# Expert tiles over two load queues and sixteen buffers, with padding rows and tables made in the last turns

## The edit

Stage 3 loads even tiles on SP's queue and odd tiles on ScalarE's, eight tiles ahead there, into 16 buffers (8 before). Padding, tables and the two halves of the bias are made in turns B + 1 and B + 2 of stage 2. As one sequence is still to be sent when padding is written, each region gets four blocks of 128 padding rows in place of one, all on SP's queue, and the last send waits until they have landed. The bias step of `fuse` comes first in place of last.

```diff
-REGION = B * S + P
+REGION = B * S + 4 * P
...
+                def pads():
+                    sp.wait_ge(pad_done, 1)
+                    sp.dma_start(rows[NE * REGION:NE * REGION + P, :], pad).then_inc(padded, 16)
+                    sp.wait_ge(ends_done, 1)
+                    for e in range(NE):
+                        end = sp.value_load(ends_i[0:1, e:e + 1], min_val=0, max_val=NE * REGION - 4 * P)
+                        sp.dma_start(rows[bass.ds(end, 4 * P), :].rearrange("(c p) d -> p c d", p=P), pad[:, None, :].to_broadcast([P, 4, ROW]))\
+                            .then_inc(padded, 16)
...
+                    if isinstance(i, int) and i == B + 1:     # SP's turn, after residual()
+                        pads()
+                        bias_rows()
...
                 def send(o):
+                    if isinstance(o, int) and o == B - 1:
+                        pool.wait_ge(padded, 16 * (NE + 1))
...
                         place(i, o)                           # VectorE's turn
+                        if isinstance(i, int) and i == B + 1:
+                            region_ends()
+                            bias_halves()
+                        if isinstance(i, int) and i == B + 2:
+                            tables()
...
-            DEPTH = 8
+            DEPTH, AHEAD = 16, 8
...
+            def load(eng, t):
+                first = eng.value_load(place_i[t:t + 1, 0:1], min_val=0, max_val=NE * REGION)
+                later(eng, out_sent[t % DEPTH], 16 * (t // DEPTH))
+                eng.dma_start(tile[:, t % DEPTH, :], rows[bass.ds(first, P), :]).then_inc(tile_in[t % DEPTH], 16)
...
             @block.sync
             def _(sp):
-                for t in range(TILES):
-                    later(sp, out_sent[t % DEPTH], 16 * (t // DEPTH))
-                    first = sp.value_load(place_i[t:t + 1, 0:1], min_val=0, max_val=NE * REGION)
-                    sp.dma_start(tile[:, t % DEPTH, :], rows[bass.ds(first, P), :]).then_inc(tile_in[t % DEPTH], 16)
+                for t in range(0, TILES, 2):
+                    load(sp, t)
...
             @block.scalar
             def _(act):
+                for t in range(1, AHEAD, 2):
+                    load(act, t)
                 for t in range(TILES):
                     act.wait_ge(x_ps, t + 1)
                     later(act, out_ps, t - 3)
                     nc.scalar.activation(x_hi[:, t % 4, :, :], ...).then_inc(hi_done, 1)
+                    if t % 2 and t + AHEAD < TILES:
+                        load(act, t + AHEAD)
```

More of the change, by code:

```diff
@@ L93, in build @@
         region = sb("region", [P, NE])
+        place_i = sb("place_i", [P, 1], I32)
+        column_i = sb("column_i", [P, 1], I32)
+        ot0 = sb("ot_hi", [P, 8, SP], F32R)
         banks = ctx.enter_context(nc.psum_tensor("banks", [P, 8, 512], F32))
@@ L325, in build @@
             ot_f = sb2("ot_f", [P, 2, QM])
-            ot = (sb2("ot_hi", [P, 8, SP], F32R), sb2("ot_lo", [P, 8, SP], F32R))
+            ot = (ot0, sb2("ot_lo", [P, 8, SP], F32R))
             pt_hi = sb2("pt_hi", [P, SP], F32R)
@@ L403, in build @@
             moe = [[columns(t, "p a b -> p (a b)") for t in x] for x in (wq, wo)]
+            bias_half = [columns(ot[1], "p a b -> p (a b)")[0:NE, k * D:(k + 1) * D] for k in range(2)]
+            bias = columns(ot[0], "p a b -> p (a b)")[0:2, 0:NE * D]
+            bias_split, bias_in = sem2("bias_split"), sem2("bias_in")
+            pad = columns(h_in, "p c d -> p (c d)")[:, 0:ROW]
+            pad_id = sb2("pad_id", [P, 1])
+            number = sb2("number", [P, 1])
+            ends = sb2("ends", [P, NE])
+            ends_i = sb2("ends_i", [P, NE], I32)
+            held = sb2("held", [P, NE])
+            upto = sb2("upto", [P, NE, NE])
+            until = sb2("until", [P, NE])
+            passed = sb2("passed", [P, NE])
+            expert = sb2("expert", [P, 1])
+            since = sb2("since", [P, 1])
+            pad_done, ends_done, padded, numbers_done = sem2("pad_done"), sem2("ends_done"), sem2("padded"), sem2("numbers_done")
             ew_in, other_in = [sem2(f"ew_in{k}") for k in range(2)], sem2("other_in")
@@ L452, in residual, with bias_rows @@
                     sp.dma_start(h_out[0:CH[2][1], 2, :], h2[0:CH[2][1], 2, :]).then_inc(hres_in, 16)
+                def pads():
[6 more added lines that the diff above has]
+                            .then_inc(padded, 16)
+                def bias_rows():
+                    sp.wait_ge(bias_split, 1)
+                    for half_ in range(2):
+                        for e in range(NE):
+                            sp.dma_start(bias[half_:half_ + 1, e * D:(e + 1) * D].bitcast(F32), bias_half[half_][e:e + 1, :].bitcast(F32)).then_inc(bias_in, 16)
                 def turn(i, L, E, A, F, R, O):
@@ L467, in turn @@
                         load(h, i, h_in_dma)
+                    if isinstance(i, int) and i == B + 1:
+                        pads()
+                        bias_rows()
                 load(h_in, 0, hin_in)
                 turns(sp, turn)
+                sp.wait_ge(bias_in, 16 * 2 * NE)
                 sp.wait_ge(sent, 48 * B)
@@ L574, in turn @@
                         mask(i + 1, 0)
+                nc.gpsimd.iota(number[:, :], [[1, 1]], base=0, channel_multiplier=1, allow_small_or_imprecise_dtypes=True).then_inc(numbers_done, 1)
                 nc.gpsimd.iota(token[:, :], [[P, 3]], base=0, channel_multiplier=1, allow_small_or_imprecise_dtypes=True).then_inc(numbered, 1)
@@ L653, in fuse_high @@
                         return
-                    e, kd = n // 2, n % 2
+                    e, kd = (n - 1) // 2, (n - 1) % 2
                     if n == 0:
@@ L659, in fuse_high @@
                         act.dma_start(ow, w["ow"]).then_inc(other_in, 16)
+                        act.dma_start(ebT, w["ebT"]).then_inc(other_in, 16)
+                        act.dma_start(ob, w["ob"]).then_inc(other_in, 16)
                         for k in range(2):
                             act.dma_start(ewT[k], w["ewT"][k]).then_inc(ew_in[k], 16)
-                        act.dma_start(ebT, w["ebT"]).then_inc(other_in, 16)
-                        act.dma_start(ob, w["ob"]).then_inc(other_in, 16)
-                    if n < 2 * NE:
+                    else:
                         act.wait_ge(fuse_ps, n + 1)
@@ L817, in fuse_low @@
                         return
-                    e, kd = n // 2, n % 2
-                    if n < 2 * NE:
-                        dve.wait_ge(fuse_hi, n + 1)
+                    e, kd = (n - 1) // 2, (n - 1) % 2
+                    if n == 0:
+                        dve.wait_ge(fuse_ps, 1)
+                        nc.vector.tensor_tensor(moe_b[:, :], S_BANK[0][0:NE, 0:D], ob, ALU.add).then_inc(fuse_saved, 1)
+                    else:
+                        dve.wait_ge(fuse_hi, n)
                         nc.vector.tensor_tensor(moe[1][kd][:, e * D:(e + 1) * D], S_BANK[n % 2][:, 0:D],
@@ L822, in fuse_low, with bias_halves @@
                                                 moe[0][kd][:, e * D:(e + 1) * D].bitcast(F32), ALU.subtract).then_inc(fuse_saved, 1)
-                    else:
-                        dve.wait_ge(fuse_ps, n + 1)
-                        nc.vector.tensor_tensor(moe_b[:, :], S_BANK[n % 2][0:NE, 0:D], ob, ALU.add).then_inc(fuse_saved, 1)
+                def bias_halves():
+                    full(dve, "at1", B)
+                    dve.wait_ge(fuse_saved, 1)
+                    nc.vector.tensor_copy(bias_half[0], moe_b[:, :])
+                    dve.drain()
+                    nc.vector.tensor_tensor(bias_half[1], moe_b[:, :], bias_half[0].bitcast(F32), ALU.subtract).then_inc(bias_split, 1)
@@ new lines, in region_ends, with tables @@
+                def region_ends():
+                    nc.vector.memset(pad, 0.0)
+                    nc.vector.memset(pad_id[:, :], float(1 << 24))
+                    nc.vector.tensor_scalar(ends[:, :], region[:, :], 1.0, None, ALU.add)
+                    dve.drain()
+                    nc.vector.tensor_copy(pad[:, 2 * D:2 * D + 1].bitcast(U32), pad_id[:, :]).then_inc(pad_done, 1)
+                    nc.vector.tensor_copy(ends_i[:, :], ends[:, :]).then_inc(ends_done, 1)
+                def tables():
+                    nc.vector.tensor_scalar(ends[:, :], region[:, :], 1.0, None, ALU.add)
+                    nc.vector.tensor_scalar(held[:, :], iota8[:, :], float(-REGION), 63.5, ALU.mult, ALU.add)
+                    nc.vector.tensor_tensor(upto[:, :, :], iota8[:, None, :].to_broadcast([P, NE, NE]), iota8[:, :, None].to_broadcast([P, NE, NE]), ALU.is_le)
+                    dve.drain()
+                    nc.vector.tensor_tensor(held[:, :], held[:, :], ends[:, :], ALU.add)
+                    dve.drain()
+                    nc.vector.tensor_scalar(held[:, :], held[:, :], 1.0 / P, None, ALU.mult)
+                    dve.drain()
```

(94 more changed lines are left out.)

## The computation

```python
logits = xt @ gate_w + gate_b
idx = jnp.argmax(logits, axis=-1)
all_out = jnp.einsum('td,edh->teh', xt, expert_w) + expert_b[None]
onehot = jax.nn.one_hot(idx, expert_w.shape[0], dtype=x.dtype)
sel = jnp.einsum('te,teh->th', onehot, all_out)
out = sel @ out_w + out_b        # and h = h + out
```

## Baseline

| what | value |
|---|---|
| median of three executions | 2775.31 us (2773.3 to 2783.78) |
| profiled execution | 2779.89 us, span of the core 2778.0 us |
| TensorE (PE) busy over the span | 2602.9 us, 94% |
| last send of rows starts on GpSimd (POOL) | 2591.5 us |
| stage 3 begins | 2599.35 us |
| first padding write, first tile load | 2600.43 us, 2610.72 us |
| first, last scatter of a tile starts | 2620.60 us, 2769.03 us |

### Its profile

How to read it: one execution, slowest core, us unless ns; L and a number is a source line. 1 busy time by engine, 2 the same in 40 slices (tenths; PEclk the granted TensorE clock), 3 DMA queues, 4 the chain that set the end, 5 groups by cost and what they waited for, 6 DMA issues and landing times. The chain is left out here.

```text
span 2778.0 us, 64121 instructions
## 1 busy us (share of the span) xinstructions
PE 2602.9 (94%) x23750; PEld 2128.0 (77%) x23750; DVE 1700.6 (61%) x3804; ACT 1205.7 (43%) x2423; POOL 1068.3 (38%) x1321
## 2 busy tenths in 40 slices
PE   7838999999999999999999999999999999978687
PEld 7827788888888888877788888888888888766465
DVE  4525566666666666666666666666666666654343
ACT  3325544444444444444554444444444444421111
POOL 3044344344443333444444333434443443421244
PEclk9969999999999999999999999999999999999687
DMA  8510000000000000000000000000000000011465
GB/s 272 170 47 5 13 18 19 15 20 20 20 20 20 20 20 20 20 20 20 20 20 20 16 20 16 20 20 20 16 20 13 20 20 17 18 48 53 127 196 151
DMA packets 73884, 114.87 MB, mean 41 GB/s; under 512 B 14781, under 2 KB 47304, under 8 KB 73808
## 3 DMA queue, kind: packets, MB, share of 16 engines
q1 hardware_dynamic: 47920, 68.31, 8.6%
q0 software_dynamic: 16288, 33.28, 3.4%
q10 hardware_dynamic: 9600, 12.24, 1.4%
HBM read 69.02 MB, written 36.79 MB: 38 GB/s over the span
## 5 line engine op out<-in xcount | busy, mean ns | idle before, releaser
L500 POOL TENSOR_TENSOR probs<-probs,tri 128x512 f32<-128x512 f32 x256 | 326.1, 1274 | 538.4 <-ACT probs L609 538.3
L867 DVE RECIPROCAL den<-banks 128x256 f32<-128x256 f32 (+1 forms) x288 | 480.8, 1669 | 20.4 <-PE banks L1162 20.3
L607 ACT ACTIVATE probs<-banks 128x768 f32<-128x768 f32 x256 | 206.4, 806 | 164.0 <-PE banks L1162 103.0
L527 POOL TENSOR_TENSOR ot_lo<-ot_f,ot_hi 128x256 fp32r<-128x256 f32 x256 | 174.2, 686 | 265.1 <-ACT ot_hi L616 264.4
L897 DVE TENSOR_TENSOR rs_sb<-banks,tri 128x512 f32<-128x512 f32 x256 | 162.0, 685 | 174.4 <-PE banks L1178 174.4
L1135 PE MATMUL banks<-qt,kt 64*128 64x256 f32 (+1 forms) x2048 | 236.5, 349 | 3.2 <-ACT probs L607 2.1
L1135 PEld LDWEIGHTS banks<-qt,kt 64*128 64x128 f32 x2048 | 176.0, 185 | 65.2 <-issue 40.1
L1162 PE MATMUL banks<-probs,v 128*64 128x256 f32 (+1 forms) x2048 | 219.8, 335 | 4.0 <-POOL probs L500 4.0
L609 ACT ACTIVATE probs<-probs 128x768 f32<-128x768 f32 x256 | 215.9, 844 | 7.5
L1162 PE MATMUL banks<-probs,ones 128*64 128x256 f32 (+1 forms) x2048 | 209.9, 326 | 0.0
L620 ACT ACTIVATE qt<-banks 128x274 f32<-128x274 f32 x256 | 101.7, 397 | 230.8 <-PE banks L1101 230.8
(11 more groups left out here) (307 smaller groups left out, 6935.8 us busy)
## 6 DMA issues: line engine op xcount, KB each, us to landing
tile<-rows SPq DMA_DIRECT2D x76, 258.0 KB, 3.0
patch<-patches SPq DMA_DIRECT2D x49, 384.0 KB, 4.2
row<-h SPq DMA_DIRECT2D x32, 256.0 KB
h_img<-emb ACTq DMA_DIRECT2D x49, 128.0 KB, 3.2
h_in<-h_img SPq DMA_DIRECT2D x32, 128.0 KB
h<-h_img SPq DMA_DIRECT2D x32, 128.0 KB
qt<-w_ewT ACTq DMA_DIRECT2D x8, 512.0 KB, 3.9
h_in<-h_img SPq DMA_DIRECT2D x32, 68.0 KB
```

Source lines behind the costliest of these rows:

```text
L500: nc.gpsimd.tensor_tensor(diag, diag, tri[:, None, None, :].to_broadcast([P, 2, 2, P]), ALU.mult).then_inc(prob_done, 1)
L527: nc.gpsimd.tensor_tensor(ot[1][:, u, 0:QM], ot_f[:, k % 2, :], ot[0][:, u, 0:QM].bitcast(F32), ALU.subtract)\
L607: nc.scalar.activation(probs[:, u % 2, :, :], banks[:, 0:2, 0:SW], ACT.Tanh, scale=HD ** -0.5 / CAP).then_inc(cap_done, 1)
L867: nc.vector.reciprocal(den[:, k % 2, 0:w], OD_BANK[k % 2][:, w:2 * w]).then_inc(inv_done, 1)
```

## A guess before measuring

Expert tiles were taken as bound by eight buffers: 111 us plus 5 us for late tiles in place of 148 us, gain 32 us, with nothing from the joint. Prediction 2743 us, range 2728 to 2761.

## Timing with the edit

New time over old: 0.9852, so faster.

The changed kernel takes 2735.74 us (median; 2731.19 to 2736.63) against 2774.31 us before (four executions now): a ratio of 0.9852, interval 0.9827 to 0.9876, or 38.6 us less.

The account below looks back on a forecast made before the run.

Parts of the forecast that it names:

- 32 us gained on the tiles: Expert tiles: 148 us for nearly all 76 tiles becomes 111 us plus 5 us for late tiles, gain 32 us.
- the joint: The passage from the image loop to the expert tiles; first tile load 11.4 us after the stage began, gain expected: nothing.
- TensorE runs dry, and its clock falls: Expert tiles: eight buffers too few for the round trip; 1.95 us a tile at granted clock 0.82.
- Sixteen buffers and a second queue remove that wait: Expert tiles: ends the load queue's 62.1 us wait, in 50 of 76 loads, for earlier outputs to leave buffers.
- Six tiles at 2.40 us, seventy at 1.38, and 5 us for late tiles: Expert tiles: six at the lower starting clock, seventy where nothing is late; 111 us, and 5 us for late tiles.
- 1.95 us a tile: Expert tiles of the kernel before: average over the 148 us that hold nearly all 76 tiles.
- The joint gives nothing: Joint: 33 pad blocks delay the last send; stage and loads begin near 2611, against first load at 2610.7 before.
- The padding was to move at 239 GB/s: Joint: 8.5 MB of pads on one queue at the old pads' rate need 36 us, to about 2603.
- a fuse step that the tables push back: Joint: a late fuse step, pushed back by the tables, stays hidden; no size of its own given.
- The way to a slower kernel: Joint and tiles: pads at 170 GB/s delay loads 14 us, transfers hold tiles at 1.95 us: 2789 us; slower 0.04.

## Afterwards

### Why the prediction was right

The main cause: the expert tiles ran dry because eight buffers were too few for the round trip of load, work and scatter, and sixteen end that. With the changed kernel's loads all on one queue, eight buffers gave 2766.88 us and sixteen 2736.07, 30.8 us less for the number of buffers alone, and the latter is the same as the changed kernel's 2735.74 with two queues. With the new loads alone put into the kernel before (sixteen buffers, two queues) it gained 31.1 us of the 38.6 to 43 us; with everything but the second queue and the added buffers it gained 12.0 us.

Point by point:

- The forecast was 2743 us, from 32 us gained on the tiles and nothing at the joint. Measured were 2735.74 us; the traces show 34.8 us between the first and the last scatter, and some 8 us ahead of the first load.
- "TensorE runs dry, and its clock falls": right, and the clock is the larger half, which the forecast did not price by itself. Of the 34.8 us between the first and the last scatter, 14.6 are idle time of TensorE that ended and 20.2 are busy time: the same matmuls took 131.8 us at a mean granted clock of 0.83 and 111.7 us at 0.99 to 1.00. The Trainium skill, in "TensorE: Matmul & The Clock Gate", section "HAM oscillation — how this bites in real kernels", tells of a kernel whose waits for loads throttle TensorE again and again. The trace before agrees in kind, with gaps shorter than the waits told of there: after 0.54, 0.46 and 0.90 us behind a late load a matmul takes 0.41 us where it took 0.28.
- "Sixteen buffers and a second queue remove that wait": the wait meant is that of the load queue for outputs to leave, 62.1 us, and as such it stayed (59.3 us on SP's queue). What went is its effect: the queue now waits far enough ahead that no tile comes late to TensorE. The second queue has no share in that. One queue moved what was needed, 255 GB/s together with the scatters. The Trainium skill says as much in "DMA: Bandwidth & Descriptors", section "Issuing engines are not separate DMA queues": starting DMAs on several engines saves only the time of the issue. The run with one queue agrees, 2736.07 against 2735.74 us.
- Six tiles at 2.40 us, seventy at 1.38, and 5 us for late tiles: the total of 116 us for 76 tiles was near the 113.6 us of 75 steps by luck, as its terms were not. Only the first step took over 2 us (2.15). Fourteen took 1.39 us each. The last sixty took 1.53 us each (91.99 us), though TensorE waited under 1 us for all other engines and DMA together: from the start of a tile's transposes to its first matmul 0.2 us passed in the fourteen and 0.33 us, on average, in the sixty, and the profile names no releaser. What sets these 0.14 us a tile stays open; it wasn't tried.
- The forecast took 1.95 us a tile for the kernel before, and 1.38 us where nothing is late, as 0.98 us of issue on GpSimd and 0.40 before it. The first divides 148 us by all 76 tiles, but 73 scatters lie in that stretch; from first to last scatter it was 1.98 us. The 1.38 us were read on GpSimd but are TensorE's pace at full clock: in the stretch at 1.39 us TensorE was busy for all of its 21.63 us, while with two queues and eight buffers GpSimd started scatters 1.29 us apart.
- "The joint gives nothing": this is the term that was mis-sized, by some 8 us, the advance of the first tile load. The padding was to move at 239 GB/s, which was read from a stretch with nine short writes and their starts and ends in it. The 33 blocks, 8.7 MB, took from 2563.9 to 2593.8 us, 291 GB/s; they were to end at 2603. With one queue and eight buffers, and all else of the change, the kernel gained 12.0 us; some of this may come from loads that start sooner after a buffer is free, as they now read their address before they wait for it (3.7 us after the scatter in place of 4.2).
- A part of that was not in the forecast at all: the bias step comes first now, and its small operands are loaded before a megabyte of expert weights. TensorE's wait there fell from 4.9 to 2.8 us, and the turns of the loop's end ran about 3.4 us earlier, with some 2 us of variation between executions. This is read from traces; the order was not run alone.
- The joint was to hide a fuse step that the tables push back: right. The tables on VectorE stand before the last fuse steps, and the last of these ended at 2596.2 us, ahead of the last send, which ended at 2597.9.
- The way to a slower kernel (padding at 170 GB/s, and transfers that hold a tile at 1.95 us) fell on both counts: 291 GB/s, and 1.51 us a tile.

### What to carry to other kernels

Divide the round trip of a buffer (load, work, store until landed) by the pace that the engine could hold: at least that many buffers are needed. An estimate for this kernel, from medians of the trace after: 4.0 us until a load has landed, 5.5 us from a tile's transposes to its scatter, 3.8 us until that has landed, 13.3 us in all, over 1.39 us is 9.6 buffers, more than eight; no number between eight and sixteen was run. A load queue that waits for stores to land does not by itself say that buffers are too few: SP's waited 62.1 us in the kernel before and 59.3 us in the changed one. What went away is that TensorE waited for loads as well, 5.8 us between the first and the last scatter before and nothing after. Where TensorE is the engine that runs dry, count the clock too: here it cost more than the waits themselves. Before loads go to a queue of an engine that also computes, see that none of them can stand waiting for a buffer, as everything behind it in that engine's program waits as well.

### What the runs showed of the hardware that was not expected

- One load queue with enough buffers kept up with 1.50 us a tile (258 KB in, 128 KB out): 255 GB/s at a DMA share of 0.82 over 100 us, with no load late after the first ones.
- The second queue with eight buffers cost 72 us against the kernel before (2851.05 against 2778.89 us): ScalarE stood before loads whose buffer was not free, and the granted clock was 0.56 over 200 us.
- Eight writes of 1,032 KB each and one of 258 KB from SBUF to DRAM on a single queue moved 291 GB/s where nine of 258 KB over two queues had shown 239 in a stretch of 10 us. With the other transfers beside them the DMA engines moved 337 GB/s then, at a share of 0.95.
